# Attention slot of a local-attention pass: order of q's projection, of hT's copy and of the waits, and a new order at the end of each pass

**Trace summary.** How to read it: one execution, slowest core, us unless ns; L and a number is a source line. 1 busy time by engine, 2 the same in 40 slices (tenths; PEclk the granted TensorE clock), 3 DMA queues, 4 the chain that set the end, 5 groups by cost and what they waited for, 6 DMA issues and landing times.

```text
span 3179.4 us, 98692 instructions
## 1 busy us (share of the span) xinstructions
PE 3021.5 (95%) x35586; PEld 2610.9 (82%) x35586; DVE 2342.6 (74%) x6543; ACT 1739.8 (55%) x4532; POOL 1654.2 (52%) x1839
## 2 busy tenths in 40 slices
PE   6999989989998999999899989989999899999889
PEld 5888878878887888998788878878888788888778
DVE  6787777677777787777677767767777688777766
ACT  4776742267777224665667772246777522454445
POOL 7777730177776124333777761037777444317610
PEclk9999999999999999999999999999999999999999
DMA  4211121021111101000211112112111200100001
GB/s 142 65 41 43 37 86 30 23 65 38 40 37 39 42 20 43 11 10 21 62 38 38 37 39 76 30 31 64 38 37 36 69 20 13 28 0 1 1 14 40
DMA packets 178771, 122.80 MB, mean 39 GB/s; under 512 B 27532, under 2 KB 175336, under 8 KB 178024
## 3 DMA queue, kind: packets, MB, share of 16 engines
q1 hardware_dynamic: 177432, 117.77, 13.8%
q10 hardware_dynamic: 1104, 1.90, 0.2%
HBM read 48.29 MB, written 20.98 MB: 22 GB/s over the span
## 4 chain that ended last, share of the span: by engine, by line
PE 80%; DVE 8%; issue 4%; ACT 3%; POOL 2%; SPq 2%; DMA 1%; DVEq 0%; ACTq 0%; POOLq 0%
PE bank L366 8%; PE bank L368 7%; PE bank L367 6%; PE pair_bank L552 6%; PE scores L511 5%; PE scores L366 4%; PE scores L367 4%; PE scores L368 4%; PE bank L481 3%; PE pair_bank L778 2%; PE pair_bank L777 2%; PE pair_bank L776 2%; PE pair_bank L366 2%; PE scores L722 2%; PE scores L721 2%
## 5 line engine op out<-in xcount | busy, mean ns | idle before, releaser
L1255 ACT ACTIVATE prob<-prob,nmax 128x192 f32<-128x192 f32 x1024 | 451.8, 443 | 241.1 <-DVE nmax L1904 241.1
L2706 POOL TENSOR_TENSOR prob<-prob,rsum 128x384 f32<-128x384 f32 x512 | 451.8, 910 | 244.3 <-DVE rsum L1910 244.3
L1447 ACT ACTIVATE gate<-scores,bias 128x512 f32<-128x512 f32 x192 | 132.2, 689 | 511.5 <-PE scores L368 511.5
L2693 POOL TENSOR_TENSOR rn<-ss,mhalf 128x16 f32<-128x16 f32 x128 | 375.3, 2932 | 10.6
L366 PE MATMUL bank<-wqkv_hi,hT_hi 128*128 128x512 f32 x768 | 338.4, 441 | 9.3 <-DVE hT_lo L1840 3.7
L2674 POOL TENSOR_TENSOR rstd<-meanvar,eps 128x4 f32<-128x4 f32 x48 | 11.0, 229 | 634.2 <-DVE meanvar L1832 634.2
L2700 POOL TENSOR_TENSOR qk<-rot_t 128x512 f32<-128x512 f32 x256 | 322.7, 1278 | 35.0 <-DVE ss L1874 28.6
L1904 DVE CUSTOM_DVE_ANT_0 prob<-scores,masks,rn 128x192 f32<-128x192 f32 x768 | 267.4, 413 | 61.5 <-issue 38.1
L368 PE MATMUL bank<-wqkv_hi,hT_lo 128*128 128x512 f32 x768 | 305.0, 397 | 0.0
L367 PE MATMUL bank<-wqkv_lo,hT_hi 128*128 128x512 f32 x768 | 302.2, 393 | 0.0
L1232 ACT ACTIVATE qk<-bank 128x512 f32<-128x512 f32 x256 | 152.5, 597 | 162.4 <-PE bank L368 162.4
(11 more groups left out here) (344 smaller groups left out, 9625.0 us busy)
## 6 DMA issues: line engine op xcount, KB each, us to landing
Vlo<-V SPq DMA_DIRECT2D x256, 64.0 KB, 2.0
Vhi<-V SPq DMA_DIRECT2D x256, 64.0 KB, 2.0
H<-Y SPq DMA_DIRECT2D x128, 64.0 KB, 1.8
H<-ya SPq DMA_DIRECT2D x128, 64.0 KB, 1.9
yb<-Y SPq DMA_DIRECT2D x128, 64.0 KB, 1.6
HB<-Y SPq DMA_DIRECT2D x32, 256.0 KB, 2.8
HB<-yb SPq DMA_DIRECT2D x32, 256.0 KB, 3.0
raw<-in_L_ffn_wqkv SPq DMA_DIRECT2D x4, 1536.0 KB, 8.0
```

What stands on the lines that cost most here:

```text
L1255: e.activation(pb, pb, ACT.Exp, bias=nm[r][:, x:x + 1], scale=-1.0, accum_out=sums[r][:, x:x + 1]).then_inc(s_acEX[gi], 1)
L2693: e.tensor_tensor(rn[u][:, :], ss[:, :], mhalf[:, :], ALU.pow).then_inc(s_plRN, 1)
L2706: e.tensor_tensor(pair, pair, rs[:, 2 * gi:2 * gi + 2].unsqueeze(2).to_broadcast([P, 2, KW]), ALU.mult).then_inc(s_plPN[gi], 1)
```

**Old kernel.**

| what | before |
|---|---|
| median of three (lowest to highest) | 3185.73 us (3183.65 to 3186.39) |
| profiled execution: time, span | 3181.24 us, 3179.4 us |
| granted TensorE clock, mean | 0.992 |
| TensorE matmul (PE) busy | 3021.5 us, 95% |
| VectorE (DVE) busy | 2342.6 us, 74% |
| ScalarE (ACT) busy | 1739.8 us, 55% |
| GpSimd (POOL) busy | 1654.2 us, 52% |
| chain that ended last | PE 80%, DVE 8%, issue 4%, ACT 3% |

**Computes.**

```python
def _layer(x, wqkv, qs, ksc, wo, lg, lb, w1, b1, w2, b2):
    h = shift_token(x)
    q, k, v = jnp.split(h @ wqkv, 3, axis=-1)      # 8 heads of 64
    q, k = rotary_xpos(l2norm(q) * qs, l2norm(k) * ksc)
    o = local_attention(q, k, v)                   # window 128, looks one window back
    x = x + o @ wo
    h = layernorm(shift_token(x)) * lg + lb
    a, g = jnp.split(h @ w1 + b1, 2, axis=-1)
    return x + (a * gelu(g)) @ w2 + b2
```

**Change tried.** On TensorE and ScalarE q's projection for T+3 (and its square) comes ahead of k's transposes for T+1. ScalarE copies hT for T+3 ahead of v for T+2, and in the last three slots of a pass that copy the output of P times V, it does so behind the probabilities' copies. TensorE waits for fewer semaphores ahead of P times V, and VectorE for fewer ahead of the masks. The sums of squares have two buffers, and q's sum is taken at the end of the slot before. At the end of a pass VectorE takes `ffn_stats`, `w1_begin` and the first piece of w1 at other places.

```diff
-        ss, rn = sb("ss", [P, 16]), [sb(f"rn{i}", [P, 16]) for i in range(U)]
+        ss0, rn = sb("ss0", [P, 16]), [sb(f"rn{i}", [P, 16]) for i in range(U)]
+        ss = [ss0, sb("ss1", [P, 16])]
...
 # TensorE
                 def pv_(T, u):
-                    for g in range(NG):
-                        e.wait_ge(s_acPT[g], G + 1 + OFF)
-                    e.wait_ge(s_acV, G + 1 + OFF)
+                    if not inside(T + 1):
+                        for g in range(NG):
+                            e.wait_ge(s_acPT[g], G + 1 + OFF)
                     e.wait_ge(s_dvOT, G + OFF)
...
-                    if inside(T + 3):
-                        e.wait_ge(s_dvHT, G + 4 + OFF)
...
+                    if inside(T + 3):
+                        qk_(T + 3, (u + 3) % U, 0)
                     if inside(T + 1):
                         tr_(T + 1, (u + 1) % U, 1)
-                    if inside(T + 3):
-                        qk_(T + 3, (u + 3) % U, 0)
...
 # ScalarE
+                    if inside(T + 3):
+                        ht(T + 3, (u + 3) % U)
                     if inside(T + 2):
                         v_(T + 2, (u + 2) % U)
-                    if inside(T + 3):
-                        ht(T + 3, (u + 3) % U)
...
-                    if inside(T + 1):
-                        tr_(T + 1, (u + 1) % U, 1)
-                    if inside(T - 1):
+                    if inside(T - 1) and (inside(T + 3) or not inside(T)):
                         ot_(T - 1, (u - 1) % U)
                     if inside(T + 3):
                         qk_(T + 3, (u + 3) % U, 0)
+                    if inside(T + 1):
+                        tr_(T + 1, (u + 1) % U, 1)
                     if inside(T):
                         pt_(T, u, 2)
                         pt_(T, u, 3)
+                    if inside(T - 1) and inside(T) and not inside(T + 3):
+                        ot_(T - 1, (u - 1) % U)
...
                 slot(NT - 2, 2)
+                T = NT - 1
+                sc_(T, 3, 0)
+                sc_(T, 3, 1)
                 w1_piece(1)
-                slot(NT - 1, 3)
+                pt_(T, 3, 0)
...
+                ot_(T - 1, 2)
...
 # VectorE
                 def sum_(T, u, j):
-                    e.wait_ge(s_plRN, 2 * G + OFF)
-                    e.tensor_reduce(ss[:, j * HEADS:(j + 1) * HEADS], ...
+                    e.wait_ge(s_plRN, 2 * G - 2 + OFF)
+                    e.tensor_reduce(ss[u % 2][:, j * HEADS:(j + 1) * HEADS], ...
...
                 def sc_(T, u):
-                    e.wait_ge(s_peSA, G + 1 + OFF)
-                    e.sem_inc(s_passed, 1)
-                    e.wait_ge(s_plRN, 2 * G + 2 + OFF)
-                    e.sem_inc(s_passed, 1)
-                    for g in range(NG):
-                        e.wait_ge(s_pePT[g], G + OFF)
-                        e.sem_inc(s_passed, 1)
                     if u == 0:
                         e.wait_ge(s_plM0, GRP * run + T // U + 1 + OFF)
                         e.sem_inc(s_passed, 1)
+                    e.wait_ge(s_pePT[NG - 1], G + OFF)
+                    e.sem_inc(s_passed, 1)
+                    e.wait_ge(s_peSA, G + 1 + OFF)
+                    e.sem_inc(s_passed, 1)
...
                 def slot(T, u):
-                    if inside(T + 2):
-                        sum_(T + 2, (u + 2) % U, 0)
...
                     if inside(T + 3):
                         qk_(T + 3, (u + 3) % U, 0)
+                        sum_(T + 3, (u + 3) % U, 0)
...
-                for u in range(U - 1):
+                for u in range(U - 2):
                     slot(NT - U + u, u)
                     extra(NIT - 1, u)
+                T = NT - 2
+                sc_(T, 2)
+                rs_(T, 2, 0)
+                norm_(T + 1, 3, 1)
+                rs_(T, 2, 1)
+                ffn_stats(run, True, 0)
                 w1_begin()
+                ot_(T - 1, 1)
+                wo_(T - 2, 0)
+                T = NT - 1
+                sc_(T, 3)
+                rs_(T, 3, 0)
                 w1_piece(0)
-                slot(NT - 1, U - 1)
+                rs_(T, 3, 1)
+                ffn_norm()
+                ot_(T - 1, 2)
+                wo_(T - 2, 1)
                 w1_piece(1)
-                ffn_norm()
                 w1_piece(2)
                 w1_piece(3)
                 slot(NT, 0)
```

More of the change, by code:

```diff
@@ L1360, in pass_A @@
                 slot(NT - 2, 2)
+                T = NT - 1
+                sc_(T, 3, 0)
+                sc_(T, 3, 1)
                 w1_piece(1)
-                slot(NT - 1, 3)
+                pt_(T, 3, 0)
+                pt_(T, 3, 1)
+                pt_(T, 3, 2)
+                pt_(T, 3, 3)
+                ot_(T - 1, 2)
                 w1_piece(2)
@@ L1872, in sum_ @@
                     e.wait_ge(s_acSQ[j], G + 1 + OFF)
-                    e.wait_ge(s_plRN, 2 * G + OFF)
-                    e.tensor_reduce(ss[:, j * HEADS:(j + 1) * HEADS], heads(half(u, j)), AX.X, ALU.add).then_inc(s_dvSS[j], 1)
+                    e.wait_ge(s_plRN, 2 * G - 2 + OFF)
+                    e.tensor_reduce(ss[u % 2][:, j * HEADS:(j + 1) * HEADS], heads(half(u, j)), AX.X, ALU.add).then_inc(s_dvSS[j], 1)
                 def norm_(T, u, j):
@@ L1922, in extra @@
                 def extra(it, u):
-                    last = isinstance(it, int) and it == NIT - 1
-                    if last and u == U - 2:
-                        ffn_stats(run, True, 0)
                     if run == 0 and u == 1 and not (isinstance(it, int) and it > GRP - 3):
@@ L1981, in begin @@
                     qk_(2, 2, 0)
+                    sum_(2, 2, 0)
                 def begin_in_linear():
@@ L2690, in pow_ @@
                     e.sem_inc(s_passed, 1)
-                    e.tensor_scalar(ss[:, :], ss[:, :], 1e-24, None, ALU.max).then_inc(s_plRN, 1)
+                    e.tensor_scalar(ss[u % 2][:, :], ss[u % 2][:, :], 1e-24, None, ALU.max).then_inc(s_plRN, 1)
                     e.wait_ge(s_plRN, 2 * G + 1 + OFF)
-                    e.tensor_tensor(rn[u][:, :], ss[:, :], mhalf[:, :], ALU.pow).then_inc(s_plRN, 1)
+                    e.tensor_tensor(rn[u][:, :], ss[u % 2][:, :], mhalf[:, :], ALU.pow).then_inc(s_plRN, 1)
                 def add_(T, u, j):
```

**Forecast.** TensorE was taken to bound the attention passes. Steady slots were to give about 18 us and the ends of the passes 12, so 3185.7 - 30 = 3156 us, with 3135 to 3176 in 8 cases of 10.

**Effect.** Faster: a run takes 2.6% less time than it did.

| what | before | after |
|---|---|---|
| median (lowest to highest), four runs each | 3185.57 us (3183.65 to 3186.39) | 3099.93 us (3098.68 to 3101.31) |
| ratio, 95% interval | | 0.9737, 0.9726 to 0.9749 |
| span of the profiled execution | 3179.4 us | 3096.9 us |
| granted TensorE clock, mean | 0.992 | 0.989 |

What follows compares the result with a forecast made beforehand.

Steps and rivals of the forecast that it cites:

- TensorE bounds the slots, and only its gaps can be given back: Attention passes: TensorE is busy 95% of the span; the change removes no work, only gaps and the waits before them.
- q's projection ahead of k's transposes hides v's copy, 4.4 us in all: Steady slots on TensorE: doing q's projection before k's transposes hides the wait for v's copy, 4.4 us in all.
- The earlier copy of hT keeps that projection from waiting: Steady slots on ScalarE: copying hT earlier keeps q's projection from waiting; no gain of its own was given.
- The shorter list ahead of P times V, under 0.1 us a slot, 5 us: TensorE ahead of P times V: fewer waits save under 0.1 us a slot in 128 slots, some 5 us.
- About 0.5 us a slot back at the masks, worth 10 us at the transposes of the probabilities: VectorE between q's sum and masks: about 0.5 us of 0.67 comes back; steady slots give back about 10 us.
- Ends of the passes, 3 us each, 12 us: Last tile of each of four passes: masks start about 3.7 us earlier, some given back, 3 us each, 12 us.
- The way to a slower time: hT's low part or k's copy too late in ScalarE's queue: Later inputs for q's projection and next scores: 0.2 us more in each of 128 slots would make about 3211 us.

**Why the prediction had the direction right and the size wrong.**

The kernel went from 3185.6 to 3099.9 us. The forecast was 3156 us, with a range down to 3135. The main cause of the gain is two gaps of TensorE in each slot of the attention passes: k's transposes waited for ScalarE to copy v, and q's projection behind them waited for hT's low part, whose first copy stood behind v's on ScalarE. With these two orders changed alone the kernel took 3134.6 us, 48.8 of the 85.6 us. The rest came with what else was changed, above all the shorter lists of waits: in the changed kernel, with the old list ahead of P times V put back it took 3130.9 us, with the old list ahead of the masks 3130.5. In the forecast the steady slots had about 18 us (its terms of 10, 4.4 and 5 add up to 19.4) and the ends of the passes 12; by the trace the slots of the passes gave 83.6 us and what follows them lost 2.2.

- **TensorE bounds the slots, and only its gaps can be given back.** Right: its 35586 matmuls stayed, and the median slot shrank from 12.05 to 11.23 us.
- **q's projection ahead of k's transposes hides v's copy, 4.4 us in all.** This is the step that failed. The mechanism was right, but the term was read from TensorE's idle time, and that is the wrong measure. The wait was 0.29 us in each slot, and only about 0.13 us of it lay beyond the end of the last transpose's record, which made 14.3 us of idle time over the run; the list of waits that was read showed 4.4 us of these. Put back alone, the old order cost 34.5 us.
- **The earlier copy of hT keeps that projection from waiting.** Right, but it was put at nothing without a reason, and here the forecast failed a second time. In the kernel before the projection waited 0.26 us in each slot for hT's low part, seen only as a start of 0.29 us after the last transpose where 0.03 is usual. With both orders changed alone the kernel won 48.8 us, where the forecast had 4.4. With hT's copy alone put back behind v's, the kernel took 3218.9 us, slower than before the change.
- **The shorter list ahead of P times V, under 0.1 us a slot, 5 us.** The mechanism was right and the term too small: putting the six waits back cost 31 us, about 0.25 us in each of 128 slots. They are all met by then, so this is the cost of passing them.
- **About 0.5 us a slot back at the masks, worth 10 us at the transposes of the probabilities.** The masks did start 0.57 us earlier. But in the kernel before nothing waited for them in the middle of the second pass, and in that of the first TensorE waited 3.5 us in all: in a usual slot the first divided probabilities were ready at 6.06 us of the slot and taken at 6.87. Thinned alone there, the list gave 3.7 us. In the changed kernel the same list is worth 30.5 us, by another path: the exponentials end earlier on ScalarE, and so does hT's copy, which q's projection now needs 1.2 us sooner in the slot.
- **Ends of the passes, 3 us each, 12 us.** Wrong. In the first pass the masks of the last tile started 2.6 us sooner after its scores (the forecast had 3.7), but P times V of that tile started 11.82 us after them, before 11.89; in the other three passes it was 12.17, 11.98 and 12.54 us, before 11.87. The trace shows the time returned in two places. TensorE waits 2.43 us for the residual Y, which stands in VectorE's queue behind the output that ScalarE now copies last, and one of GpSimd's divisions takes 1.99 us instead of 0.83 beside the piece of w1 that went behind the masks. From the last scores to the next pass the four ends together took 2.2 us more. These ends were read in the trace only and not run alone; with the two orders changed alone, and the ends as before, the same stretches took 1639.0 us against 1641.9.
- **The way to a slower time: hT's low part or k's copy too late in ScalarE's queue.** It did not come, since the changed copy order brings hT in 0.4 us early; it is what the run with hT behind v showed, at 3218.9 us.

Part of the steady gain was returned. 0.82 us in 28 slots of four passes would be 92 us, and the passes gave 83.6. In the first pass, which gave 16.4 us where the others gave 20.4 to 24.2, VectorE normalizes the layer's input ahead of the masks in every fourth slot, and such a slot takes 12.84 us (before: 12.67). And one slot in the second pass grew from 12.01 to 15.64 us and one in the fourth from 12.00 to 16.18. TensorE stops there for 2.6 and 3.1 us at what the profile calls issue, in the middle of products that wait for nothing, and the granted clock is 0.50 in the 3.4 us behind each stop. In the trace a 16 KB DMA packet of the kind "instruction" starts 2.4 and 2.3 us before TensorE goes on, while the weights of the feed-forward part fill the DMA engines; such a packet also stands 2.2 to 2.9 us ahead of the end of each of the twelve waits for issue at P times V. That points to code that is loaded late, but no run shows it.

The Trainium skill, "Perfetto Trace Analysis", section "Identifying the Most-Contended Engine", says that matmul busy time does not tell how close TensorE is to its limit, as matmuls are pipelined, and that the busy share of the weight loads is better. This case agrees: matmul busy time fell by 64 us for equal work, that of the weight loads stayed within 4 us and its share rose from 82 to 84%.

**What to carry to other kernels.**

On a pipelined engine measure a wait by the distance between starts, against the same pair of instructions where nothing waits, and multiply it by the number of slots; the list of waits showed 4.4 us of idle time where 34 us were to be had. When an engine's work is moved forward, move the producer of its input forward too: with one half of such a pair alone undone this kernel was 119 us slower. Put the wait that ends last at the end of a list of waits, and drop those that an earlier one already implies; at six met waits in 128 slots the list alone cost 31 us.

**What the runs showed of the hardware.**

Waits that are long met are not free on TensorE: six of them ahead of P times V cost about 0.04 us each (0.25 us a slot by the time lost, 0.17 to 0.33 by the median slots). On VectorE four waits fewer, each with its increment, and the slowest put last brought the masks forward by 0.57 us.

TensorE's clock fell at the end of the pass in both kernels, each time when TensorE had stood still: for 2.96 us up to 425.50 before the change, and for 2.43 us up to 411.85 after it. Busy times by stretch, first of the kernel before (the share of the clock stands behind the five engines):

```profile
417.00:425.40 8.40, 4.81 (x140) 4.50 (x140) 7.29 (x30) 4.91 (x18) 2.00 (x3) 1.00 0.18 41
425.40:428.70 3.30, 3.20 (x12) 1.97 (x12) 0.64 (x2) 2.19 (x6) 2.40 (x4) 0.53 0.00 0
```

TensorE's first row behind the stop of the kernel before:

```profile
425.50 0.43 PE L527 MATMUL scores<-misc,prob 128*128 128x128 f32 x1 [2.96 <-POOL prob L2706]
```

The kernel after:

```profile
409.00:411.80 2.80, 0.42 (x3) 0.18 (x3) 1.33 (x3) 1.42 (x5) 0.00 (x0) 1.00 0.00 0
411.80:414.20 2.40, 2.35 (x65) 2.20 (x65) 1.58 (x3) 0.00 (x0) 0.00 (x0) 0.71 0.09 27
414.20:416.40 2.20, 2.20 (x12) 2.20 (x12) 0.00 (x0) 0.00 (x0) 0.00 (x0) 0.54 0.03 7
...
672.20:675.60 3.40, 3.40 (x17) 3.40 (x17) 0.00 (x0) 0.00 (x0) 1.68 (x3) 0.50 0.41 32
```

At 0.53 and 0.54 of full speed it is near the lower of its two levels, 1.2 GHz. Before, the slow stretch held the transposes of the probabilities; after, it holds P times V and the output projection. So the new order moved the slow stretch and did not remove it. The last line is of the slot in the second pass that took 15.64 us: it follows the stop of 2.6 us.

At the end of the pass GpSimd and VectorE also slowed each other. The first of GpSimd's four divisions started 0.16 us after VectorE's piece of w1 (which reads two tensors from SBUF, the on-chip memory), took 1.99 us and ended 0.69 us after the piece; a division with no such neighbour took 0.83 us. The four normalizations of VectorE, each of which started behind a division, took 0.82 to 0.91 us each, and 0.41 us where GpSimd was idle, while the three divisions beside them took 0.87 us. The Trainium skill, "SBUF — State Buffer", section "Summary: rules for kernel authors", says that where a VectorE instruction is in a two-port mode, or has two inputs in SBUF while the GpSimd one reads SBUF, the one that issues second is blocked until the first has finished. The rows agree with that for the division behind the piece of w1; no run here separates the two.
